# Two casts moved to ScalarE, a pass shifted by a chunk, and unread matmuls placed elsewhere in a normalized attention and feed-forward kernel

### What is the reference?

```python
x = L0_attn_u                                   # (1, 8192, 2048)
# attention part, on z = layernorm(x)
state = z @ W_b_rank @ W_b_state                # 2048 -> 64 -> 256
state = _apply_butterfly(state, A_factors)      # eight 2x2 factors
x = x + state @ W_c_rank @ W_c_model + D_vec * z
# feed-forward part, on z = layernorm(x)
g = z @ ((gate_w - 128) * gate_scale).T         # 8192 wide
u = z @ ((up_w - 128) * up_scale).T
x = x + (silu(g) * u) @ ((down_w - 128) * down_scale).T
```

### What was edited?

The casts of the identity (`identb`, `identh`) and of the projection into `wb` go from VectorE to ScalarE, between its squares of chunks 1 and 2, and 5 and 6. The cast of chunk 6 on VectorE comes ahead of the multiplication by `dv_sb`. The third pass starts at chunk 12 instead of 11; of the eight chunks that are left of it behind the loop, four come ahead of the matmuls on `g_sb`, and four behind the turn of `rows`. Unread matmuls: four behind each of the chunks 4 to 6 instead of three behind each of 4 to 8; six new ones ahead of the first spread, four new ones behind it; then 11 instead of 6, and 8 instead of 10.

```diff
-BK = 11
+BK = 12
...
-                if 4 <= k < 9:
-                    idle_work(PQ, 3)
+                if 4 <= k < 7:
+                    idle_work(PQ, 4)
             bk = 2 * (KC - BK)
-            for k in range(bk, bk + 3):
+            for k in range(bk, bk + 4):
                 pass_b(k)
...
-            for k in range(bk + 3, KC):
-                pass_b(k)
...
             mm.then_inc(st_mm, 1)
+            for k in range(bk + 4, KC):
+                pass_b(k)
...
+            idle_work(PS, 6)
             t.wait_ge(rc_done, 1)
             spread(PX, lambda i: rcol[:, i:i + 1].to_broadcast([128, 128]), r1_mm)
+            idle_work(PS, 4)
             t.wait_ge(e_done, 2)
...
-            idle_work(PA, 6)
+            idle_work(PA, 11)
             t.wait_ge(rc_done, 2)
...
-            idle_work(PA, 10)
+            idle_work(PA, 8)
             t.wait_ge(t3c_in, 16)
...
+                if k == 1:
+                    s.wait_ge(ident_set, 1)
+                    s.copy(identb[:, :], ident[:, :]).then_inc(idents_cp, 1)
+                    s.copy(identh[:, :], ident[:, :]).then_inc(idents_cp, 1)
+                if k == 5:
+                    s.wait_ge(wcm_cent, 1)
+                    s.copy(wb[:, :].rearrange("p (k r) -> p k r", r=128)[:, :, 64:128],
+                           wcm_f[:, :].rearrange("p (k r) -> p k r", r=64)).then_inc(wq1_done, 1)
...
-            v.wait_ge(ident_set, 1)
-            v.tensor_copy(identb[:, :], ident[:, :]).then_inc(idents_cp, 1)
-            v.tensor_copy(identh[:, :], ident[:, :]).then_inc(idents_cp, 1)
...
-            v.wait_ge(wcm_cent, 1)
-            v.tensor_copy(wb_v[:, :, 64:128], wcm_v).then_inc(wq1_done, 1)
+            cast(6)
             v.wait_ge(wq1_done, 1)
             v.tensor_mul(wcm_v, wcm_v,
                          dv_sb[:, :].unsqueeze(2).to_broadcast([128, KC, 64])).then_inc(wdv_done, 1)
-            cast(6)
```

### What does the profiler show before the change?

One profiled execution on the slowest core, in us unless ns is written; L12 is line 12 of the kernel. 1 busy time (PEld: TensorE's weight loads), 2 busy tenths in 40 slices (PEclk: granted clock), 3 DMA queues, 4 the chain that ended last, 5 costly groups with the idle time before them and its releaser, 6 DMA issues.

```text
span 1260.2 us, 17437 instructions; the slowest of 8 cores (1256.7 to 1260.2 us)
## 1 busy us (share of the span) xinstructions
PE 1235.7 (98%) x5723; PEld 554.8 (44%) x5723; DVE 814.9 (65%) x1306; ACT 638.8 (51%) x587; POOL 108.2 (9%) x121
## 2 busy tenths in 40 slices
PE   4999999999999999999999999999999999999998
PEld 1344444444444444444444444444444444444443
DVE  7497777775546777776455676666445677567554
ACT  3366535445564544445565454444656535445561
POOL 8400000001110000000111000000111000000111
PEclk9899999999999999999999999999999999999999
DMA  8912333243666334233676211101667111111665
GB/s 288 328 51 67 80 105 83 68 101 71 147 121 147 84 69 113 70 84 69 132 136 135 65 36 49 51 34 51 121 130 139 46 51 43 42 51 34 138 103 111
DMA packets 33767, 121.16 MB, mean 96 GB/s; under 512 B 3936, under 2 KB 4144, under 8 KB 33680
## 3 DMA queue, kind: packets, MB, share of 16 engines
q0 software_dynamic: 11472, 41.24, 21.9%
q1 hardware_dynamic: 21760, 78.65, 17.9%
q10 hardware_dynamic: 448, 0.15, 0.1%
HBM read 69.97 MB, written 50.33 MB: 95 GB/s over the span
## 4 chain that ended last, share of the span: by engine, by line
PE 97%; DMA 1%; DVE 1%; issue 1%; ACT 0%; SPq 0%; DVEq 0%; ACTq 0%
PE bank L723 13%; PE bank L729 13%; PE bank L687 13%; PE bank L694 13%; PE bank L672 13%; PE bank L703 13%; PE bank L699 13%; PE bank L631 2%; DMA x_sb<-u_in 1%; PE bank L515 1%; PE bank L715 1%; PE bank L623 1%; PE bank L621 1%; PE bank L510 0%; PE bank L528 0%
## 5 line engine op out<-in xcount | busy, mean ns | idle before, releaser
L802 ACT ACTIVATE w<-raw,n 128x2048 f16<-128x2048 uint8 x188 | 366.1, 1997 | 0.0
L826 ACT COPY ts<-bank 128x512 f32<-128x512 f32 x94 | 55.0, 585 | 260.9 <-PE bank L672 260.8
L1149 DVE TENSOR_TENSOR ts<-bank,ts 128x512 f32<-128x512 f32 x93 | 64.3, 692 | 160.8 <-PE bank L687 160.8
L723 PE MATMUL bank<-xt,w 128*128 128x512 f16 x496 | 117.2, 379 | 0.0
L694 PE MATMUL bank<-xh,w 128*128 128x512 f16 x496 | 117.2, 379 | 0.0
L672 PE MATMUL bank<-xh,w 128*128 128x512 f16 x496 | 117.2, 379 | 0.0
L687 PE MATMUL bank<-xt,w 128*128 128x512 f16 x496 | 117.2, 379 | 0.0
L703 PE MATMUL bank<-xh,w 128*128 128x512 f16 x496 | 117.2, 379 | 0.0
L699 PE MATMUL bank<-xt,w 128*128 128x512 f16 x496 | 117.2, 379 | 0.0
L729 PE MATMUL bank<-xh,w 128*128 128x512 f16 x496 | 117.2, 379 | 0.0
L1156 DVE TENSOR_TENSOR ts<-bank,ts 128x512 f32<-128x512 f32 x93 | 64.3, 692 | 40.9 <-PE bank L694 40.9
(11 more groups left out here) (197 smaller groups left out, 1654.0 us busy)
## 6 DMA issues: line engine op xcount, KB each, us to landing
raw<-w_d SPq DMA_DIRECT2D x96, 512.0 KB, 3.4
out_d<-ts POOLq DMA_DIRECT2D x62, 512.0 KB, 7.4
x_sb<-u_in SPq DMA_DIRECT2D x8, 1024.0 KB, 20.5
out_d<-x_sb SPq DMA_DIRECT2D x16, 512.0 KB, 18.2
xs<-u_in SPq DMA_DIRECT2D x16, 512.0 KB, 3.4
out_d<-xs POOLq DMA_DIRECT2D x16, 512.0 KB, 6.0
sg_sb<-out_d SPq DMA_DIRECT2D x2, 512.0 KB, 8.6
out_d<-sg_sb SPq DMA_DIRECT2D x4, 256.0 KB, 3.1
```

What stands on the lines that cost most here:

```text
L723: mm = t.matmul(BD, wk(n, A22, k), mv(T4, k), start=False, stop=(k == NP - 1), skip_group_check=True)
L802: s.activation(w_sb[(n + 2) % NW][:, b * WB:(b + 2) * WB], raw_sb[(n + 2) % NR][:, b * WB:(b + 2) * WB], AF.Identity, bias=n128[:, :]).the ...
L826: s.copy(ts(n, P1), BA).then_inc(p1_cp, 1)
L1149: v.tensor_add(ts(n, U2), BB, ts(n, P1)).then_inc(u2_done, 1)
```

### How fast was the old version?

| what | before |
|---|---|
| time, median of 3 runs | 1261.64 us (1260.1 to 1302.04) |
| the profiled execution, time | 1261.77 us |
| its span, slowest core | 1260.2 us (others 1256.7 to 1258.3) |
| TensorE busy | 1235.7 us (98%) |
| VectorE busy | 814.9 us (65%) |
| ScalarE busy | 638.8 us (51%) |
| TensorE's granted clock, 30 to 40 us | 0.74 |
| TensorE's granted clock, 60 to 70 us | 0.54 |
| TensorE's granted clock, 70 to 110 us | 1.00 |

### What happened to the run time?

About level: a run takes 0.16% less time than it did.

The kernel after took 1259.37 us (median of 20 runs) beside 1261.56 us before (20 runs); the ratio is 0.9984, 95% interval 0.9977 to 0.9991. Since each core has its own span and the parts of this change differ by about a microsecond, I also give the **mean span**, over the eight cores and the undisturbed runs: 1258.20 us before (21 runs), 1255.33 us after (18 runs), so 2.9 us less; a kernel's standard error is 0.08 to 0.14 us unless another is given. The 1258.20 us come from the runs beside the first four experiments, where the slowest core of before took 1261.8 us in the mean; beside the kernel after it took 1261.1 us, and after took 1259.1 us.

The account below looks back on a forecast made before the run. TensorE runs the units gapless from about 113 us, so the opening moves the end one for one. Gains of 3.1, 0.5 and 2.0 us sum to 5.6, less one for the clock: 1257.0 us, 8 in 10 between 1253.5 and 1261.0.

Parts of the forecast that it names:

- the casts and the unread matmuls in the opening: Opening: projection cast off VectorE 1.1 us, unread matmuls gone behind chunks 7 and 8 1.28 and 0.75 us; 3.1 us.
- the third pass: Around the turn of sums: eight matmuls free 1.9 us ahead of it, 1.4 us returns behind it; net gain 0.5 us.
- the first output matmul: After the turn: filled gaps keep the clock up, ten unread matmuls become eight at about 0.22 us; gain 2.0 us.
- The step that failed: Unread matmuls: 1.28 and 0.75 us behind chunks 7 and 8, 2.0 us ahead of the first output matmul.
- The casts: Opening: the projection's cast, 1.10 us, leaves VectorE's chain, so chunk 7 should start about 1.1 us earlier.
- The one microsecond taken off: Opening: one us deducted from the gain for a clock that rises later where unread work is removed.
- The collision in the turn: Behind the turn TensorE has near 5.3 us of work where the next small matmuls started after 3.8; returns 1.4 us.
- The strongest way to the other side: Turn: clock stays low, fifteen added unread matmuls cost 5.9 us against 3.1 saved, about 1264.4 us; no separate chance given.

Follow-up runs that it names:

- the first four experiments: Before with third pass, casts or unread matmuls changed alone; after less ten unread matmuls in the turn: mean spans 1255.01, 1258.17, 1257.15, 1254.92 us.

### Why was the prediction right, and where its terms were wrong?

The forecast was 1257.0 us (1253.5 to 1261.0): a gain of 5.6 us, added up from 3.1 us for the casts and the unread matmuls in the opening, 0.5 us for the third pass and 2.0 us for the first output matmul, less one for the clock. Measured were 1259.37 us beside 1261.56 us. The direction held, the size was half. Below, "mean span" is the time from a core's first record to its last, in the mean over the eight cores and the runs of a kernel; "small sums" are those that TensorE makes for VectorE behind chunk 7.

**The main cause** is the third pass. Put into the kernel before by itself, its later start and the four chunks behind the turn of sums brought the cores' mean span from 1258.20 to 1255.01 us, at least as much as the whole change did (1255.33 us, from runs of another session). Two things make it up. Eight matmuls leave TensorE's path ahead of the turn: from the small sums to the turn seven cores of before took 20.8 us, and all eight 18.9 us with the third pass moved, so 1.9 us, as the forecast said. And the four chunks fill a wait in which TensorE had stood idle for 2.04 us: with them the granted clock from 50 to 60 us was 0.98 to 1.00, without them 0.66 to 0.83, and leaving them out, work and all, cost 0.94 us of mean span (standard error 0.17). The Trainium skill's page "TensorE: Matmul & The Clock Gate", in Part 1: The HAM clock gate, says that the throttled state is the default and that activity releases it. The trace agrees for this stretch: with the wait empty TensorE's clock fell there, and with it filled it did not.

How the 0.94 us come about is not shown. In the two traced executions the units started 0.7 us later without the four chunks, and 0.5 us of that stood already at the small sums, which the edit does not touch.

**The step that failed is the sizing of the unread matmuls from the slowest core.** The forecast took 2.0 us for the six behind chunks 7 and 8 and 2.0 us for the ten ahead of the first output matmul, at 0.25 to 0.43 us each. Those rows come from core 7 of before, whose clock was 0.74 from 30 to 40 us and 0.54 from 60 to 70. On the other cores the clock was 1.00 in the first stretch and 0.70 to 1.00 in the second. The six were worth 1.0 us: from the small sums to the end of chunk 15 seven cores of before took 16.7 us, and all eight took 15.7 to 15.8 with only the unread matmuls changed. The ten ahead of the first output matmul were worth next to nothing on six of the eight cores: there the time from the second spread to the first output matmul was 4.35 to 4.6 us before, and it is 4.35 us on all cores after, since that matmul waits for VectorE. Only on the other two had it been 6.2 us, and even those passed on only 1.1 of their 1.9 us: from the first output matmul to the first unit they took 43.3 us before and 44.1 us after. From the second spread to the first unit, clock and all, the eight cores took 49.6 us before and 49.2 us after in the mean: 0.4 us where 2.0 were booked. With all edits of unread matmuls and nothing else the mean span fell by 1.05 us.

**The casts** were taken as 1.1 us. Moved by themselves they gave nothing (1258.17 against 1258.20 us). The saving on VectorE up to chunk 7 is real but smaller, 0.4 to 0.8 us between traces. Against it stand two losses. On four of eight cores the clock fell behind chunk 7, which cost them 1.5 to 1.6 us; these four had the longest idle stretches ahead of that chunk, though that those made it fall is not shown. And on every core of each kernel with the casts on ScalarE, TensorE lost 0.28 us in the units at a matmul that waits for VectorE, where the forecast took it that nothing is touched there. What the casts do inside the whole change was not isolated.

**The one microsecond taken off** was for a clock that rises later in the opening because unread work is removed. With only the unread matmuls changed it did not: all eight cores stood at 1.00 from 30 to 36 us. In the whole change cores 6 and 7 stood at 0.75 and 0.72 there, and from the small sums to the turn they took 19.1 us where the other six took 17.9 to 18.3, so some 0.3 us in the mean of the cores.

**The collision in the turn** was forecast rightly, 1.4 us returned: it measured 1.0 us behind the turn (from its end to the small matmuls on `e_sb` 4.9 against 3.9 us; the forecast's 3.8 us for the latter is 3.9 in its own rows). But it was booked as the price of the moved chunks, beside a gain of the ten added unread matmuls by the clock. The chunks alone cost nothing there, and they alone keep the clock from 50 to 60 us. The ten unread matmuls are what returns the microsecond: added to the third pass alone they raised the mean span by 1.7 us (1256.67 us). The parts' gains, 3.2, 0.0 and 1.05 us, sum to 4.3 us and the whole gave 2.9; this collision is the likely reason for most of the difference. Taking the ten out of the whole change brought `e_sb` 1.0 us forward behind the turn and left the clock at 1.00 from 50 to 60 us; its gain in time, 0.4 us with a standard error of 0.3, is not settled.

That the time still lay inside the range is partly luck: the casts, the six and the ten matmuls were booked too high, and the third pass with its collision too low, at 0.5 us where the third pass with those ten unread matmuls measured 1.5 us (1256.67 against 1258.13 us).

The strongest way to the other side, a clock that stays low in the turn, did not come: from 50 to 60 us it was 1.00 on all eight cores after.

### What carries over to other kernels?

If TensorE must wait for a chain of small operations, put real matmuls into the wait that are not needed until later: here they left the path ahead and kept the clock at 0.98 to 1.00 from 50 to 60 us, and ten unread matmuls on top of them only delayed what followed, by 1.0 us. Before a duration is taken as a price, look at it on several cores; the slowest core here was the one on which the clock had happened to fall, and its rows priced what seven others did not have. And follow a saving to the end of its stretch: an earlier matmul gains little where the ones behind it wait for another engine.

### What did the runs show of the hardware that was not expected?

The place where the clock falls moves, and it differs from core to core of one run. In the kernel after, cores 0, 2 and 3 had a stretch at 0.52 to 0.80 from 65 to 70 us and the other five were at 1.00. From the first output matmul to the first unit the five took 44.1 us, cores 0 and 2 took 45.8, and core 3, where the fall was the deepest, 47.1. A fall just ahead of the first output matmul was cheaper: with the third pass moved and the ten unread matmuls added, seven cores stood at 0.66 to 0.72 from 60 to 65 us, and from the second spread to the first unit they took 48.4 to 48.6 us, as the one at 1.00 did (48.4 us). So in the kernel after 1.7 to 3.0 us of a core's span were decided from 65 us on, as much as the change itself gained, and the time is that of the slowest core.
